# Loads moved from the first norm's block into the experts' block, and ScalarE's two tasks exchanged

## The chip, the cores and the metric

The kernel runs on all 8 cores of one Trainium2 chip, each with its own program run on its own data: two sequences of 1024 tokens, four cores to a sequence. The cores exchange nothing; each takes a whole sequence in and gives out two of its eight tiles of 128 tokens. The metric is the device time in microseconds (us) of the slowest core. Each core has five engines with queues of their own: TensorE (PE: matmuls; PEld: its weight loads), VectorE (DVE), ScalarE (ACT), GpSimd (POOL) and SyncE (SP), which here only issues DMAs.

## The reference

Six layers work on x (2 x 1024 x 256). The change touches the start: the first layer norm and the first mixture of experts.

```python
x = L0_attn_x
x = x + 0.5 * _L0_ffn_ref(_layernorm(x), gate_w, gate_b, w1, w2, w3, sw1, sw2, sw3)
x = x + _L0_attn_ref(_layernorm(x), ...)          # softmax attention
x = x + 0.5 * _L0_ffn_ref(_layernorm(x), ...)     # the same experts again
x = x + 0.5 * _L1_ffn_ref(_layernorm(x), ...)     # ternary weights
x = x + _L1_attn_ref(_layernorm(x), ...)          # squared attention
x = x + 0.5 * _L1_ffn_ref(_layernorm(x), ...)

def _L0_ffn_ref(x, gate_w, gate_b, w1, w2, w3, sw1, sw2, sw3):
    scores = sqrt(softplus(x @ gate_w.T))
    _, idx = top_k(scores + gate_b, 2)             # of 8 experts
    cw = one_hot(idx) * scores                     # combine weights
    y = sum over e: ((silu(x @ w1[e].T) * (x @ w3[e].T)) * cw[:, e]) @ w2[e].T
    return y + shared expert
```

## The kernel before

Every engine's work is written out by hand as a program of its own inside a Block. A Block ends with a barrier: each engine drains, reports, and starts on the next Block only when all five have reported. In the profile these drains and semaphores carry the line at which the block ends, 175 for the first norm's block.

`load_start` (line 114) has a small block of its own, in which SyncE issues half of x and two constants, and ScalarE the other half of x. It then returns a list `loads` of 34 further loads, in this order: w1 and w3 (both are called w in the profile, as is w2), with the semaphore `experts_loaded`; eight constants and gate weights (`gate_loaded`); sel and w2 (`down_loaded`); w_gate_up and w_proj, the raw weights of the ternary layer, of 2 and 1 MB (`raw_loaded`); and 20 weights and constants of the later layers (`late_loaded`).

`first_norm` (line 160) is the next block. SyncE issues the whole list (line 180). VectorE takes the statistics of x (156) and normalizes its eight tiles (206); TensorE turns them by 16 transposes into four PSUM banks (234), two for each half of the tokens; ScalarE copies each bank to the high part of x in fp16 (245), and VectorE subtracts that from the bank for the low part (216). Ahead of its high parts ScalarE runs `meanwhile`, which is `squares` of `moe_layer` (2133): w1 and w3 squared (2136, 128 x 3328 each), from which a bound for a scale is made later.

`experts` (line 550) is the block after. TensorE first takes the gate's scores (302), then 52 small matmuls on the squares (513), waits for `down_loaded`, and goes through the steps of the experts: for each of 13 chunks of hidden units and each half of the tokens eight matmuls (605), with silu on ScalarE (672) and the product on VectorE (690); a chunk is combined (615, 703), split into halves (661, 695) and multiplied by w2 (627) five to seven steps later. VectorE starts with a split of the gate's weights (292 to 296), then waits for the scores, sums them (319) and goes on with `Route.softplus`, the scale's bound (521 to 529) and the choice of the experts. SyncE has no program in this block.

Beside these steps, at step numbers given by `Beside`, work for later layers is placed: from step 5 on ScalarE casts a piece of w_gate_up (786), which waits for `raw_loaded` to reach 32, so for both raw weights; at step 21 TensorE rotates attention weights (1069), which waits for all late weights.

Of the kernel before, what the change touches and what calls it, by code (L numbers as in the profile page):

```python
# [20 lines left out]
E = 8  # L21
# [92 lines left out]
def load_start(k, dram, X, C, L, W, raws):  # L114

    k.x_loaded = [k.sem(f"x_loaded{n}") for n in range(NCH)]
    k.norm_loaded = k.sem("norm_constants_loaded")
    k.gate_loaded = k.sem("gate_weights_loaded")
    k.experts_loaded = k.sem("gate_and_up_weights_loaded")
    k.down_loaded = k.sem("down_weights_loaded")  # L120
    k.raw_loaded = k.sem("w_ffn_loaded")
    k.late_loaded = k.sem("late_weights_loaded")
    k.stored = k.sem("out_stored")
    xv = dram["x"].rearrange("b (i p) d -> p (b i) d", p=P)
    early = ("neghalf", "identf")
    with k.nc.Block() as block:

        def load_x(eng, n):
            tiles = slice(n * TPC, (n + 1) * TPC)
            eng.dma_start(X[:, tiles, :], xv[:, tiles, :]).then_inc(k.x_loaded[n], 16)  # L130

        @block.sync
        def _(sp):
            load_x(sp, 0)
            for name in early:
                sp.dma_start(C[name][:], dram[name]).then_inc(k.norm_loaded, 16)

        @block.scalar
        def _(act):
            load_x(act, 1)  # L140

    k.n_norm = len(early)
    gate = [C[n] for n in C if n not in early] + [W["gate_w"], W["gate_b"]]
    names = {id(t): n for n, t in {**C, **W, **L}.items()}
    groups = [([W["w1"], W["w3"]], k.experts_loaded), (gate, k.gate_loaded), ([W["sel"], W["w2"]], k.down_loaded)]
    loads = [(t[:], dram[names[id(t)]], sem) for tensors, sem in groups for t in tensors]
    k.n_gate = len(gate)
    loads += [(raw[:, :, :], dram[name], k.raw_loaded) for name, raw in raws]
    loads += [(t[:], dram[n], k.late_loaded) for n, t in L.items()]
    k.n_late = len(L)  # L150
    return loads


def token_stats(dve, stats, X, t, done):
# [5 lines left out]
def first_norm(k, X, PS, identf, neghalf, XH, XL, loads, meanwhile):  # L160

    nc = k.nc
    with ExitStack() as ctx:
        stats = k.stats[:, 0:TT, :]
        w = [k.sb(ctx, f"ln_w{i}", [P, TT], F32) for i in range(7)]
        mean, dif, m2, d2, v1, var, rstd = w
        XN = k.sb(ctx, "ln_xn", [P, 2, TPC, D], F32)
        stat_done = k.sem("stat_done")
        var_ready = k.sem("var_ready")
        rstd_ready = k.sem("rstd_ready")  # L170
        xn_ready = k.sem("xn_ready")
        xt_ready = k.sem("xt_ready")
        hi_ready = k.sem("hi_ready")
        evacuated = k.sem("evacuated")
        with nc.Block() as block:

            @block.sync
            def _(sp):
                for dst, src, loaded in loads:
                    sp.dma_start(dst, src).then_inc(loaded, 16)  # L180

            @block.vector
            def _(dve):
                for t in range(TT):
                    if t % TPC == 0:
                        dve.wait_ge(k.x_loaded[t // TPC], 16)
                    token_stats(dve, stats, X, t, stat_done)
                dve.wait_ge(stat_done, TT)
                dve.tensor_tensor(mean[:, :], stats[:, :, 1], stats[:, :, 4], ALU.add).then_inc(stat_done, 1)
                dve.tensor_tensor(dif[:, :], stats[:, :, 1], stats[:, :, 4], ALU.subtract).then_inc(stat_done, 1)  # L190
                dve.tensor_tensor(m2[:, :], stats[:, :, 2], stats[:, :, 5], ALU.add).then_inc(stat_done, 1)
                dve.wait_ge(stat_done, TT + 3)
                dve.tensor_scalar(mean[:, :], mean[:, :], 0.5, None, ALU.mult).then_inc(stat_done, 1)
                dve.tensor_tensor(d2[:, :], dif[:, :], dif[:, :], ALU.mult).then_inc(stat_done, 1)
                dve.tensor_scalar(v1[:, :], m2[:, :], 1.0 / D, LN_EPS, ALU.mult, ALU.add).then_inc(stat_done, 1)
                dve.wait_ge(stat_done, TT + 6)
                dve.scalar_tensor_tensor(out=var[:, :], in0=d2[:, :], scalar=0.25, in1=v1[:, :],
                                         op0=ALU.mult, op1=ALU.add).then_inc(var_ready, 1)
                dve.wait_ge(rstd_ready, 1)

                def normalize(n):
                    if n >= 2:
                        dve.wait_ge(xt_ready, KD * (n - 1))
                    for j in range(TPC):
                        t = TPC * n + j
                        dve.tensor_scalar(XN[:, n % 2, j, :], X[:, t, :], mean[:, t:t + 1], rstd[:, t:t + 1],
                                          ALU.subtract, ALU.mult).then_inc(xn_ready, 1)

                normalize(0)
                for n in range(NCH):  # L210
                    if n + 1 < NCH:
                        normalize(n + 1)
                    chunk = slice(n * CH, (n + 1) * CH)
                    for d in range(KD):
                        dve.wait_ge(hi_ready, KD * n + d + 1)
                        dve.tensor_tensor(XL[:, d, chunk], PS[:, KD * (n % 2) + d, 0:CH], XH[:, d, chunk],
                                          ALU.subtract).then_inc(evacuated, 1)

            @block.gpsimd
            def _(pool):  # L220
                pool.wait_ge(k.norm_loaded, 16 * k.n_norm)
                pool.wait_ge(var_ready, 1)
                pool.tensor_tensor(rstd[:, :], var[:, :], neghalf[:, 0:TT], ALU.pow).then_inc(rstd_ready, 1)

            @block.tensor
            def _(pe):
                pe.wait_ge(k.norm_loaded, 16 * k.n_norm)
                for n in range(NCH):
                    pe.wait_ge(xn_ready, TPC * (n + 1))
                    if n >= 2:  # L230
                        pe.wait_ge(evacuated, KD * (n - 1))
                    for d in range(KD):
                        for j in range(TPC):
                            mm = pe.transpose(PS[:, KD * (n % 2) + d, j * P:(j + 1) * P],
                                              XN[:, n % 2, j, d * P:(d + 1) * P], identf[:, :])
                        mm.then_inc(xt_ready, 1)

            @block.scalar
            def _(act):
                meanwhile(act)  # L240
                for n in range(NCH):
                    chunk = slice(n * CH, (n + 1) * CH)
                    for d in range(KD):
                        act.wait_ge(xt_ready, KD * n + d + 1)
                        act.activation(XH[:, d, chunk], PS[:, KD * (n % 2) + d, 0:CH],
                                       ACT.Copy).then_inc(hi_ready, 1)


class Route:
# [65 lines left out]
    def softplus(self, dve):  # L315

        f = {name: t[:, :, :] for name, t in self.T.items()}
        dve.wait_ge(self.scores_ready, 1)
        self.chain(dve, dve.tensor_reduce(f["sc"], self.G.rearrange("p t c e -> p t e c"), X_AX, ALU.add))
        self.chain(dve, dve.scalar_tensor_tensor(out=f["nab"], in0=f["sc"], scalar=-1.0, in1=f["sc"],  # L320
                                                 op0=ALU.mult, op1=ALU.min))
        dve.tensor_scalar(f["sp"], f["sc"], 0.0, None, ALU.max).then_inc(self.nab_ready, 1)
        self.chain(dve, dve.memset(self.CWT[:, :], 0.0))
        self.chain(dve, dve.memset(self.cw[:, :, E:E + 1], 1.0))

    def softplus_end(self, dve):
        f = {name: t[:, :, :] for name, t in self.T.items()}
# [219 lines left out]
        dve.reciprocal(self.inverse[:, :], self.scale[:, :]).then_inc(self.ready, 1)  # L547


def experts(k, X, PS, XH, XL, W, C, stat_done, beside, squared=None):  # L550

# [7 lines left out]
    with ExitStack() as ctx:  # L561
# [22 lines left out]
        STEPS = NCH * JC  # L584

        with nc.Block() as block:

            @block.gpsimd
            def _(pool):
# [1534 lines left out]
def moe_layer(k, X, PS, C, W, XH, XL, norm, beside, loads=()):  # L2124

    with ExitStack() as ctx:
        if not loads:
            experts(k, X, PS, XH, XL, W, C, norm.stat_done, beside)
        else:
            W2 = k.sb(ctx, "weight_squares", [P, 2, KD, JC * P], BF16)  # L2130
            squares_ready = k.sem("weight_squares_ready")
# [3 lines left out]
                    act.wait_ge(k.experts_loaded, 32)  # L2135
                    act.activation(W2[:, a, :, :], W[name][:, :, :], ACT.Square).then_inc(squares_ready, 1)

            first_norm(k, X, PS, C["identf"], C["neghalf"], XH, XL, loads, squares)
            experts(k, X, PS, XH, XL, W, C, norm.stat_done, beside, (W2, squares_ready))


def place_hidden_scale(beside, fs, squares, WQ, C, bank, proj):
# [243 lines left out]
```

## Time and profile before

| | us |
|---|---|
| median of 3 runs | 690.43 |
| lowest and highest | 689.77 and 690.87 |
| the profiled run, its own time | 690.98 |
| its span on the slowest core, core 6 | 689.0 |
| spans of cores 0 to 7 | 683.4, 687.9, 683.1, 683.8, 687.7, 683.3, 689.0, 685.9 |
| TensorE busy, share of the span | 559.4, 81% |
| VectorE | 468.5, 68% |
| ScalarE | 350.2, 51% |
| GpSimd | 194.7, 28% |

A span runs from a core's first to its last instruction. In forty equal slices of the span of core 6, TensorE is busy in tenths 1, 0, 8, 8 in the first four slices of 17.2 us, while DMA is busy 8, 9, 1, 0. TensorE's granted clock is given as a share of full speed: 1.00 is 2.4 GHz and 0.5 is 1.2 GHz.

### The profile page before, as it was taken

What the parts mean: (1) busy time and instruction counts of PE and PEld (TensorE: products, weight loads), DVE (VectorE), ACT (ScalarE), POOL (GpSimd) and SP (SyncE); (2) the same over time, 40 slices, a digit from 0 to 9 for tenths busy, and PEclk for the clock granted to TensorE, in tenths of its full rate; (3) what the DMA queues carried; (4) which work ended last, traced back from release to release, by engine and by line L of the source; (5) the groups of instructions that cost most, each with busy time, mean ns of one, the idle gap of its engine ahead of it and who ended that gap; (6) DMA issues with size and microseconds to landing.
All of it is one profiled execution on the core that took longest, in us unless ns stands there. A gap on an engine that the chain in (4) does not pass through costs nothing. (4 is left out here: it accounts for less than half of the span.)

```text
span 689.0 us, 9323 instructions; the slowest of 8 cores (683.1 to 689.0 us)
## 1 busy us (share of the span) xinstructions
PE 559.4 (81%) x3318; PEld 252.5 (37%) x3318; DVE 468.5 (68%) x907; ACT 350.2 (51%) x532; POOL 194.7 (28%) x206
## 2 busy tenths in 40 slices
PE   1088888879999999999987659989698839879956
PEld 1044445533312222222232325545455534333335
DVE  3178997858688999999943157999765671562224
ACT  1346652324146777777778143544255604467724
POOL 1014765440012332122332500475044550000003
PEclk9679999989559999999999779999999957999978
DMA  8910000000000000000000000000000000000000
GB/s 244 298 60 1 0 1 1 0 24 10 9 8 1 1 2 0 2 2 2 1 1 0 1 1 1 1 1 1 0 1 1 0 1 0 0 17 1 2 0 17
DMA packets 7314, 12.36 MB, mean 18 GB/s; under 512 B 2740, under 2 KB 5364, under 8 KB 7012
## 3 DMA queue, kind: packets, MB, share of 16 engines
q1 hardware_dynamic: 6740, 11.24, 5.4%
q10 hardware_dynamic: 528, 0.52, 0.3%
q8 instruction: 27, 0.44, 0.3%
q14 instruction: 19, 0.16, 0.1%
HBM read 11.43 MB, written 0.26 MB: 17 GB/s over the span
## 5 line engine op out<-in xcount | busy, mean ns | idle before, releaser
L1496 DVE TENSOR_REDUCE maxima<-banks 128x1 f32<-128x512 f32 x256 | 159.8, 684 | 19.0 <-PE banks L1322 18.5
L1469 ACT ACTIVATE pt<-banks 128x1024 f32<-128x1024 f32 x128 | 125.3, 1023 | 40.4 <-PE banks L1347 39.2
L1322 PE MATMUL banks<-k_stack,q_stack 48*128 48x512 f16 x256 | 88.5, 416 | 8.4 <-DVE o L1513 1.6
L605 PE MATMUL banks<-x_high,w 128*128 128x512 f16 x208 | 82.5, 397 | 3.3 <-DVE moe_s L690 3.3
L605 PE MATMUL banks<-x_low,w 128*128 128x512 f16 x208 | 82.2, 395 | 0.0
L1360 PE MATMUL banks<-pt,v_aug 128*32 128x512 f32 x512 | 70.6, 624 | 4.2 <-POOL pt L1575 3.6
L627 PE MATMUL banks<-w,moe_h_halves 128*128 128x256 bf16 x416 | 55.2, 277 | 15.6 <-DVE moe_h_halves L695 12.6
L1575 POOL TENSOR_TENSOR pt<-pt,mask_factor 128x512 f32<-128x512 f32 x32 | 40.5, 1265 | 97.1 <-ACT pt L1469 97.1
L1347 PE MATMUL banks<-q_stack,k_stack 58*128 58x512 f16 x256 | 65.4, 390 | 1.6 <-ACT pt L1469 1.6
L1322 PEld LDWEIGHTS banks<-k_stack,q_stack 48*128 48x128 f16 x256 | 19.6, 95 | 104.7 <-DVE maxima L1496 83.5
L672 ACT ACTIVATE moe_s<-banks 128x512 f32<-128x512 f32 x52 | 30.7, 595 | 48.8 <-PE banks L605 45.4
L627 PEld LDWEIGHTS banks<-w,moe_h_halves 128*128 128x128 f16 x416 | 39.2, 99 | 36.2 <-DVE moe_h_halves L695 21.5
L695 DVE TENSOR_TENSOR moe_h_halves<-moe_h,moe_h_halves 128x512 f16<-128x512 f32 x52 | 51.2, 984 | 1.2 <-ACT moe_h_halves L661 0.6
L661 ACT ACTIVATE moe_h_halves<-moe_h 128x512 f16<-128x512 f32 x52 | 32.6, 627 | 31.1 <-DVE moe_h L703 28.6
L690 DVE SCALAR_TENSOR_TENSOR moe_s<-banks,moe_scale,moe_s 128x512 f32<-128x512 f32 x52 | 38.5, 744 | 10.9 <-PE banks L605 6.7
L888 PE MATMUL banks<-x_high,wq_ternary 128*128 128x512 f16 (+1 forms) x96 | 34.1, 365 | 6.7 <-PEq L104 5.4
L703 DVE TENSOR_TENSOR moe_h<-banks,moe_s 128x512 f32<-128x512 f32 x52 | 35.4, 682 | 2.1 <-PE banks L615 1.7
L2071 ACT ACTIVATE pt<-banks 128x512 f32<-128x512 f32 x48 | 28.3, 598 | 12.4 <-PE banks L2030 11.4
L888 PE MATMUL banks<-x_low,wq_ternary 128*128 128x512 f16 (+1 forms) x96 | 34.1, 366 | 0.0
L959 POOL TENSOR_TENSOR ff_ss<-ff_ss,ff_sq 128x512 f32<-128x512 f32 (+1 forms) x21 | 26.3, 1251 | 21.8 <-ACT ff_sq L931 21.6
L996 DVE SCALAR_TENSOR_TENSOR ff_h<-banks,ffn_scale,ff_s 128x512 f32<-128x512 f32 (+1 forms) x24 | 15.9, 661 | 23.0 <-PE banks L888 22.5
L605 PEld LDWEIGHTS banks<-x_high,w 128*128 128x128 bf16 x208 | 21.0, 101 | 27.6 <-DVE moe_s L690 4.3
(313 smaller groups left out, 885.7 us busy)
## 6 DMA issues: line engine op xcount, KB each, us to landing
w<-in_w SPq DMA_DIRECT2D x3, 832.0 KB, 9.5
w_gate_up<-in_w_gate_up SPq DMA_DIRECT2D x1, 2048.0 KB, 14.9
w_proj<-in_w_proj SPq DMA_DIRECT2D x1, 1024.0 KB, 17.1
x<-in_x SPq DMA_DIRECT2D x1, 512.0 KB, 6.7
x<-in_x ACTq DMA_DIRECT2D x1, 512.0 KB, 8.1
wqk<-in_wqk SPq DMA_DIRECT2D x1, 512.0 KB, 13.4
copies<-in_copies SPq DMA_DIRECT2D x1, 512.0 KB, 6.0
stacks<-in_stacks SPq DMA_DIRECT2D x1, 512.0 KB, 6.0
```

The costliest lines, as they stand in the source:

```text
L605: mm = pe.matmul(PS[:, bank, :], w[:, d, cols], src[:, d, n * CH:(n + 1) * CH], start=(d == 0 and q == 0), stop=(d == 1 and q == 1))
L627: mm = pe.matmul(Y[:, j, :], HP[:, b, part, j * P:(j + 1) * P], W["w2"][:, c, :], start=(c == 0 and part == 0 and j % 2 == 0), stop=(c == ...
L690: dve.scalar_tensor_tensor(out=S[:, b, :], in0=PS[:, 2 + s % 2, :], scalar=hs.scale[:, c:c + 1], in1=S[:, b, :], op0=ALU.mult, op1=ALU.mul ...
L695: dve.tensor_tensor(HP[:, s % 2, 1, :], H[:, s % 2, :], HP[:, s % 2, 0, :], ALU.subtract).then_inc(halves_ready, 1)
L703: dve.tensor_tensor(H[:, s % 2, :], PS[:, 4, :], S[:, s % RING, :], ALU.mult).then_inc(h_ready, 1)
L888: mm = pe.matmul(PS[:, bank, 0:CH], GU[:, d, cols_at(off + c * P, P)], src[:, d, n * CH:(n + 1) * CH], start=(d == 0 and q == 0), stop=(d ...
L1322: pe.matmul(take("max", a), QS[rows, p, j * P:(j + 1) * P], KS[rows, (p // 2) % NKV, half * CH:(half + 1) * CH], start=True, stop=True).th ...
L1347: pe.matmul(PS[:, g, :], KS[rows, unit, st * P:(st + 1) * P], QS[rows, p, :], start=True, stop=True).then_inc(score_ready, 1)
L1360: mm = pe.matmul(PO[32 * g:32 * g + 32, :], VA[:, ev % NKV, st, :], PT[:, r % 2, g, :], start=(st == 0), stop=True, skip_group_check=True)
L1469: act.activation(PT[:, r % 2, heads, :], PS[:, heads, :], ACT.Exp).then_inc(exp_done, 1)
L1496: dve.tensor_reduce(M[:, p, cols_at(TPC * e + j, 1), half], PS[:, RING["max", a][0], :], X_AX, ALU.max).then_inc(max_done, 1)
L1575: pool.tensor_tensor(probs, probs, factor[:, :].unsqueeze(1).broadcast_to([P, GRP, P]), ALU.mult).then_inc(masked, 1)
```

## The change

The list of loads is cut in two behind w2. Its first 12 are issued in the first norm's block as before; the other 22 go to a new SyncE program in the experts' block. On ScalarE the four high parts of x come first and the two squares behind them. In `Route.softplus` two memsets, of the combine rows and of a column of ones, move ahead of the wait for the scores.

```diff
@@ load_start
-    return loads
+    first = sum(len(tensors) for tensors, _ in groups)
+    return loads[:first], loads[first:]
@@ first_norm
             def _(act):
-                meanwhile(act)
                 for n in range(NCH):
...
                                        ACT.Copy).then_inc(hi_ready, 1)
+                meanwhile(act)
@@ Route.softplus
         f = {name: t[:, :, :] for name, t in self.T.items()}
+        self.chain(dve, dve.memset(self.CWT[:, :], 0.0))
+        self.chain(dve, dve.memset(self.cw[:, :, E:E + 1], 1.0))
         dve.wait_ge(self.scores_ready, 1)
...
         dve.tensor_scalar(f["sp"], f["sc"], 0.0, None, ALU.max).then_inc(self.nab_ready, 1)
-        self.chain(dve, dve.memset(self.CWT[:, :], 0.0))
-        self.chain(dve, dve.memset(self.cw[:, :, E:E + 1], 1.0))
@@ experts
-def experts(k, X, PS, XH, XL, W, C, stat_done, beside, squared=None):
+def experts(k, X, PS, XH, XL, W, C, stat_done, beside, squared=None, loads=()):
...
         with nc.Block() as block:
+
+            @block.sync
+            def _(sp):
+                for dst, src, loaded in loads:
+                    sp.dma_start(dst, src).then_inc(loaded, 16)
@@ moe_layer
-            first_norm(k, X, PS, C["identf"], C["neghalf"], XH, XL, loads, squares)
-            experts(k, X, PS, XH, XL, W, C, norm.stat_done, beside, (W2, squares_ready))
+            first, rest = loads
+            first_norm(k, X, PS, C["identf"], C["neghalf"], XH, XL, first, squares)
+            experts(k, X, PS, XH, XL, W, C, norm.stat_done, beside, (W2, squares_ready), rest)
```

SyncE's queue around the end of the first norm's block, before (a branch is the end of a block's program; w_15 is w2):

```order
L180 DMA sel<-in_sel 128x1664
L180 DMA w_15<-in_w 128x3328
L180 DMA w_gate_up<-in_w_gate_up 128x4096
L180 DMA w_proj<-in_w_proj 128x2048
L180 DMA wq<-in_wq 128x512
...
L180 DMA stacks<-in_stacks 128x2048
L175 UNCONDITIONAL_BRANCH
```

and the same place after the change, where the line numbers are those of the changed kernel:

```order
L181 DMA sel<-in_sel 128x1664
L181 DMA w_15<-in_w 128x3328
L176 UNCONDITIONAL_BRANCH
L589 UNCONDITIONAL_BRANCH [waits barrier_Pool_Activation_PE_DVE_SP_release]
L592 DMA w_gate_up<-in_w_gate_up 128x4096
L592 DMA w_proj<-in_w_proj 128x2048
L592 DMA wq<-in_wq 128x512
...
L592 DMA stacks<-in_stacks 128x2048
L587 UNCONDITIONAL_BRANCH
```

The barrier between the two blocks now stands behind w2; 22 issues stand behind it.

ScalarE's queue in the first norm's block and on entering the experts' block, before (w_12 and w_13 are w1 and w3):

```order
L2136 ACT_TABLE_LOAD
L2136 ACTIVATE weight_squares<-w_12 128x3328 [waits gate_and_up_weights_loaded_166]
L2136 ACTIVATE weight_squares<-w_13 128x3328 [waits gate_and_up_weights_loaded_166]
L245 ACTIVATE x_high<-banks 128x512 [waits xt_ready_193] x4
L175 UNCONDITIONAL_BRANCH
L655 UNCONDITIONAL_BRANCH [waits barrier_Pool_Activation_PE_DVE_SP_release]
L309 ACTIVATE rt_ex<-rt_nab 128x64 [waits minus_magnitude_ready_227,down_weights_loaded_167]
```

and after:

```order
L245 ACT_TABLE_LOAD
L245 ACTIVATE x_high<-banks 128x512 [waits xt_ready_193] x4
L2142 ACTIVATE weight_squares<-w_12 128x3328 [waits gate_and_up_weights_loaded_166]
L2142 ACTIVATE weight_squares<-w_13 128x3328 [waits gate_and_up_weights_loaded_166]
L176 UNCONDITIONAL_BRANCH
L661 UNCONDITIONAL_BRANCH [waits barrier_Pool_Activation_PE_DVE_SP_release]
L310 ACTIVATE rt_ex<-rt_nab 128x64 [waits minus_magnitude_ready_227,down_weights_loaded_167]
```

The squares moved behind the high parts and are now the last work ahead of the barrier; the number of table loads is the same.

## Rows read from the trace of the kernel before

**Rows 1.** Spans and mean granted clock of the cores:

```profile
core 1: 687.9 us, clock 0.924
...
core 4: 687.7 us, clock 0.909
...
core 6: 689.0 us, clock 0.904
```

**Rows 2.** Timeline, core 6, SyncE's queue: start us, us, queue, line, issue:

```profile
11.81 0.49 SPq L180 DMA_DIRECT2D w<-in_w  x1
...
33.02 0.56 SPq L180 DMA_DIRECT2D stacks<-in_stacks  x1
```

**Rows 3.** Timeline, core 6, engines; in brackets the idle time before:

```profile
14.53 3.49 PE L234 MATMUL banks<-identf,ln_xn 128*128 128x128 f32 x16 [14.53 <-DVE ln_xn L206]
...
15.10 5.84 ACT L2136 ACTIVATE weight_squares<-w 128x3328 bf16<-128x3328 bf16 x2 [11.20 <-DMA w<-in_w]
...
20.85 2.04 ACT L245 ACTIVATE x_high<-banks 128x512 f16<-128x512 f32 x4
21.46 2.49 DVE L216 TENSOR_TENSOR x_low<-banks,x_high 128x512 f16<-128x512 f32 x4 [5.78 <-ACT x_high L245]
...
34.01 0.17 DVE L292 CAST gate_parts<-gate_w 128x16 bf16<-128x16 f32 x1 [10.06 <-PEq L175]
```

**Rows 4.** The tile w, core 6: from issue to landing of its three loads:

```profile
DMA to landing us min/median/max: 9.2/9.5/12.1
```

**Rows 5.** Line 175, core 6: drains, ns min/median/max, start us:

```profile
L175 ACTq DRAIN  x1: 4866/4866/4866, 18.1 to 18.1; - x1
...
L175 SPq DRAIN  x1: 122/122/122, 33.6 to 33.6; - x1
```

**Rows 6.** Timeline, core 4, transposes and the experts' first step:

```profile
15.54 3.65 PE L234 MATMUL banks<-identf,ln_xn 128*128 128x128 f32 x16 [15.54 <-DVE ln_xn L206]
...
33.20 0.17 DVE L292 CAST gate_parts<-gate_w 128x16 bf16<-128x16 f32 x1 [8.52 <-PEq L175]
```

**Rows 7.** Core 1: timeline of VectorE, and a window with its clock:

```profile
34.56 0.17 DVE L292 CAST gate_parts<-gate_w 128x16 bf16<-128x16 f32 x1 [10.71 <-PEq L175]
...
38.56 0.17 DVE L521 COPY moe_scale_tmp<-banks 128x13 f32<-128x13 f32 x1 [0.15 <-PE banks L513]
...
35.00:38.00 3.00, 2.37 (x75) 2.38 (x76) 1.93 (x9) 0.34 (x2) 0.00 (x0) 1.00 0.86 249
```

**Rows 8.** Timeline, core 6, VectorE from the scores to the bound:

```profile
36.15 0.36 DVE L319 TENSOR_REDUCE rt_sc<-banks 128x64 f32<-128x192 f32 x1 [0.84 <-PE banks L302]
...
37.05 0.48 DVE L323 MEMSET cwt<- 128x512 uint32 x1
...
37.61 0.07 DVE L324 MEMSET rt_cw<- 128x8 f32 x1
...
38.02 0.17 DVE L521 COPY moe_scale_tmp<-banks 128x13 f32<-128x13 f32 x1 [0.15 <-PE banks L513]
```

**Rows 9.** Windows, core 6; the last three columns: clock, DMA share, GB/s:

```profile
0.00:5.00 5.00, 0.00 (x0) 0.00 (x0) 0.00 (x0) 1.28 (x1) 0.20 (x4) 1.00 0.59 168
...
20.00:25.00 5.00, 0.00 (x0) 0.00 (x0) 2.49 (x4) 2.89 (x5) 0.00 (x0) 0.61 0.94 301
...
30.00:35.00 5.00, 0.00 (x0) 0.00 (x0) 0.85 (x6) 0.00 (x0) 0.00 (x0) 0.50 0.79 258
35.00:40.00 5.00, 4.92 (x92) 3.55 (x93) 3.54 (x18) 1.54 (x2) 0.84 (x1) 0.50 0.53 175
```

**Rows 10.** Timeline, core 6: what waits for raw and late weights:

```profile
52.24 0.62 ACT L786 ACTIVATE wq_ternary<-w_gate_up 128x512 bf16<-128x512 f32 x1
...
110.95 1.03 PE L1069 MATMUL banks<-rope_q,wq 128*128 128x256 f32 x4
```

**Rows 11.** DMA queues, core 6, 36 to 38 us: packets, MB, share:

```profile
q8 instruction: 1, 0.02, 4.3%
```

**Rows 12.** DMA issues, core 6: KB, us to landing:

```profile
ones<-in_ones SPq DMA_DIRECT2D x1, 0.5 KB, 7.0
```

## The prediction

> **What bounds the kernel now.** I read the spans of all cores first: the time is set by the slowest core, core 6 at 689.0 us, with cores 1 and 4 close below it [rows 1]. The page's run took 690.98 us, so 1.98 us lie around the span, and it stands 0.55 us above the median of 690.43 us. Most of the span is work in which TensorE and VectorE hold each other up; the change touches only the first 45 us of it, so I read that stretch in order of time. On SyncE's queue all loads but the first four stand in one row: the last that the experts need (the third w, which is w2) is issued at 11.81 us for 0.49, the rest follow it, and the last of all goes out at 33.02 [rows 2]. In the same block the engines are done far earlier: TensorE has turned x by 18.0, ScalarE squares two weights from 15.10 and then makes the high parts until 22.9, VectorE's low parts end at 23.95, and then VectorE does nothing until 34.01, for 10.06 us (the two columns of its next row) [rows 3]. The releaser named there is the block's end. The rows of line 175 tell who was late at it: ScalarE's drain was over at 22.97, SyncE's, which took 0.12 us, only at about 33.75 [rows 5]. So each core waits some 10 us for a queue to finish issuing transfers that nobody needs yet, and the way into the experts is what ends last there. That SyncE's drain took 0.12 us although its last loads were still moving says that only the issuing is waited for, not the landing.
>
> **Part 1, the loads.** 22 DMA issues leave this block and go to the SyncE program of the experts' block; twelve remain, the last ending at 12.3 us. SyncE is then the first to arrive, and the block ends with its slowest engine. With this part alone that would be VectorE at 23.95; from SyncE's drain (33.75) to VectorE's next start (34.01) it took 0.26 us, so the experts would start at 24.2, a gain of 9.8 us on core 6. What the experts wait for at their start has landed by then: the three w took 9.5 us in the median and 12.1 at most from issue to landing [rows 4], which puts w2 at 21.3, at the latest 23.9; nothing that stands ahead of it moves.
>
> **Part 2, ScalarE's order.** The four high parts (2.04 us, 0.5 each) now come before the two squares (5.84 us) [rows 3]. The high parts are paced by the 16 transposes, which end at 14.53 + 3.49 = 18.0; the last high part starts 0.1 later, and the squares 0.5 after that, at 18.6. They end at 24.4. Before, ScalarE worked without a gap from 15.10 to 22.9; now it idles between high parts, and ends 1.5 us later. VectorE's low parts, which trailed it, are then done at about 19.4 and trail no more. With ScalarE's 0.08 to its drain and the same 0.26, the experts start at 24.77. So this part costs 0.5 us of what the first gives. Core 6 gains 34.01 - 24.77 = 9.24 us, and ends at 679.8.
>
> The other cores don't all gain this. Core 4 has its x later: transposes from 15.54 for 3.65 us, and its wait was shorter, to 33.20 [rows 6]. By the same steps: 19.19 + 0.1 + 0.5 + 5.84 + 0.08 + 0.26 = 25.97, a gain of 7.2 us, from 687.7 to 680.5. Core 1, if its transposes are no later than core 4's, starts by 25.97 in place of 34.56 [rows 7], gains 8.6 and ends at 679.3 or less. Core 4 therefore becomes the slowest by a small margin, and the span falls from 689.0 to 680.5: 8.5 us.
>
> **Part 3, the two memsets.** They took 0.48 and 0.07 us behind the gate's scores, and now stand before them [rows 8]. Ahead of the scores VectorE is idle for 0.84 us, from 35.31 to 36.15, so they fit: they cost nothing. They win nothing either: behind them, the first copy of the scale bound (38.02) waited 0.15 us more for TensorE's 52 small matmuls. With that cover gone they would cost their 0.55 us. From the block's start to that copy core 6 takes 4.01 us at a granted clock of 0.5, core 1 takes 4.00 (34.56 to 38.56) at 1.00 [rows 7 to 9]: this stretch isn't paced by TensorE's clock, so a different clock after the shorter pause changes nothing. Value taken: 0.
>
> **What the moved loads meet.** They start at 24.8 instead of 12.3 and run beside the experts. Two waits can meet them. The first is the cast of w_gate_up on ScalarE, which waits for both raw weights (3.15 MB) and stands at 52.24 [rows 10], hence at 43.0 after. With two issues and a start-up of 1.5 us in all, they flow from 26.3. At 301 GB/s (20 to 25 us [rows 9]) they have landed after 10.5 us, at 36.8; at 258 GB/s (30 to 35 us) at 38.5. Slack: 4.5 to 6 us. The second is TensorE's wait for all late weights, at 110.95 [rows 10], 102 after: 20.7 us of issues, as in [rows 2], and 7 us to land, as the small load of [rows 12] took, end at about 52.5. No cost. Slower work from traffic isn't to be seen either: the small VectorE steps took 0.17 us each, the copy of the bound at 38.02 as the split of gate_w at 34.01, while DMA still had a share of 0.53 [rows 3, 8, 9]. So the cost is taken as 0, bounded by the rivals below.
>
> Sum: 690.98 - 8.5 = 682.5 for a run like the page's, and 690.43 - 8.5 = 681.9 for the median. Everything behind the experts' start only shifts. What does not shift with it is the granted clock, which falls and rises in stretches of its own; core 6 had 0.904 in the mean and core 1 0.924, with spans 1.1 us apart [rows 1]. One core's luck with it moves the slowest by 1 to 3 us either way.
>
> **Rivals.** (a) *Code refills wait behind the loads.* At the experts' start an instruction packet came at 36 to 38 us, inside the window in which DMA still had a share of 0.53 [rows 9, 11], and no engine stopped visibly. After the change the refills of the first 23 us of the experts all fall under a DMA share near 1. A small load that stood in the busy queues (ones, 0.5 KB) took 7.0 us to land [rows 12]; a refill that took as long, with an engine out of code, costs up to 7 us once: 688.9, and half of it 685.4. Against it: the packet that came beside the loads before cost nothing. The Trainium skill (Runtime: NRT & Kernel Launch, Instruction fetch mechanics) says that the sequencer fetches the next block of code by a DMA queue of its own while it runs the current one, mostly hidden, but that a taken branch out of the fetched window stalls; by the first half the time is the 681.9 above, by the second this rival. The trace agrees with the first: the branch into the experts' block, taken at a DMA share of 0.79 [rows 9], cost no more than 0.26 us.
>
> (b) *The raw weights come late.* At 168 GB/s, the lowest of the busy windows (0 to 5 us, with its start-up in it [rows 9]), 3.15 MB take 18.7 us and land at 45.0, 2 us after the cast wants them. ScalarE then holds its queue, the next silu and so the product: 683.9.
>
> (c) *Slower than before.* The same wait, but with the experts' own traffic cutting the loads to a third of 258 GB/s: 86 GB/s, 36.6 us, landed at 62.9, the cast 19.9 us late: 681.9 + 19.9 = 701.8. The sign turns where the wait eats the 8.5 us, at a landing after 51.5, which is 3.15 MB / 25.2 us = 125 GB/s. No window of busy loads is as low.
>
> (d) *The move does nothing*, since the block would still wait for loads in flight. The last of them, w2, would have to land after 24.4; SyncE's drain of 0.12 us speaks against any such wait. It could give 690.4.
>
> **How the numbers follow.** Forecast 0.84, (a) 0.07, (b) 0.05, (c) 0.02, (d) 0.02. The forecast's own spread is the clock's 1 to 3 us, and the 0.7 us between cores 4 and 6; with (b) and the mild half of (a) the range is 678.5 to 685.5. What a measurement can tell from no change is about 0.2%, 1.4 us: faster 0.96, same 0.02 ((d)), slower 0.02 ((c)).
>
> **What would show it.** Right: on core 6 the first step of the experts (split of gate_w) at 24 to 25.5 us, with ScalarE's drain the last of the block; high parts at 15.6 to 18.7 and squares from 18.6; the memsets in the gap before the scores with the copy of the bound still 4.0 us after the block's start; SyncE's 22 issues from 24.8 to about 45; the cast at 43 with no wait for DMA. Wrong: an idle ScalarE before the cast with w_gate_up as releaser (b), gaps without a releaser on TensorE between 25 and 48 us (a), or an experts' start still at 33 (d). More than 4.0 us from the block's start to the copy of the bound would mean that the loads slow the engines.

## The result and the profile after

| | before | after |
|---|---|---|
| median, us | 690.43 | 681.88 |
| ratio, 95% interval | | 0.9872 (0.9853 to 0.989) |
| the profiled run, its own time | 690.98 | 681.88 |
| span of the slowest core | 689.0 (core 6) | 680.0 (core 4) |
| experts' first step on VectorE, mean of 8 cores | 33.65 | 25.08 |
| first product, mean of 8 cores | 43.93 | 35.35 |

The kernel is 1.3% faster; the interval stands for 7.6 to 10.1 us. Some executions, of whichever kernel, are some per cent longer at a lower clock on one die and are left out here and below, while three with only two cores slowed are counted (699.5 us of the kernel before, beside the last four experiments; 695.2 with the raw weights last; 685.2 with the scores ahead) and shift the ratios by up to 0.2%, the medians by less than 0.4 us. The last two rows are the starts of the split of gate_w (line 292 before, 293 after) and of the first product (690 and 696): both moved by 8.6 us, and the time by 8.55 us between the medians. With single runs from 679.5 to 683.0 us that close an agreement is in part luck. The cores' spans, answering to [rows 1]:

```profile
core 1: 677.5 us, clock 0.928
...
core 4: 680.0 us, clock 0.913
...
core 6: 675.9 us, clock 0.920
```

Core 4 is the slowest in this run, at 680.0. It is so by little: in two further runs of the same kernel cores 7 and 1 were. The same stretch as [rows 3], core 6:

```profile
14.00 3.65 PE L235 MATMUL banks<-identf,ln_xn 128*128 128x128 f32 x16 [14.00 <-DVE ln_xn L207]
15.12 0.60 ACT L245 ACTIVATE x_high<-banks 128x512 f16<-128x512 f32 x1 [11.22 <-PE banks L235]
...
17.68 0.60 ACT L245 ACTIVATE x_high<-banks 128x512 f16<-128x512 f32 x1 [0.26 <-PE banks L235]
18.18 5.83 ACT L2142 ACTIVATE weight_squares<-w 128x3328 bf16<-128x3328 bf16 x2
18.31 0.69 DVE L217 TENSOR_TENSOR x_low<-banks,x_high 128x512 f16<-128x512 f32 x1 [0.16 <-ACT x_high L245]
24.26 0.33 SPq L592 DMA_DIRECT2D w_gate_up<-in_w_gate_up  x1
24.31 0.17 DVE L293 CAST gate_parts<-gate_w 128x16 bf16<-128x16 f32 x1 [5.31 <-PEq L176]
```

ScalarE waits 0.26 us for each bank of the transposes, then squares until 24.0, and the experts begin 0.3 us behind that. VectorE's wait for the block's end has shrunk from 10.06 to 5.31 us; all of it but the 0.3 us of the barrier is now ScalarE's squares. The drains of that block on core 4 (answering to [rows 5]; duration in ns, start in us) name the last one:

```profile
L176 SPq DRAIN  x1: 122/122/122, 12.6 to 12.6; - x1
...
L176 ACTq DRAIN  x1: 6351/6351/6351, 18.6 to 18.6; - x1
L176 DVEq DRAIN  x1: 725/725/725, 19.3 to 19.3; - x1
```

SyncE is through at 12.7 us, VectorE at 20.0, ScalarE at 24.95. Core 4 from its transposes to the bound, answering to [rows 6] and [rows 8]:

```profile
14.94 3.65 PE L235 MATMUL banks<-identf,ln_xn 128*128 128x128 f32 x16 [14.94 <-DVE ln_xn L207]
...
25.25 0.17 DVE L293 CAST gate_parts<-gate_w 128x16 bf16<-128x16 f32 x1 [5.31 <-PEq L176]
...
26.60 0.48 DVE L319 MEMSET cwt<- 128x512 uint32 x1
...
27.16 0.07 DVE L320 MEMSET rt_cw<- 128x8 f32 x1
...
27.46 0.36 DVE L322 TENSOR_REDUCE rt_sc<-banks 128x64 f32<-128x192 f32 x1 [0.24 <-PE banks L303]
...
29.25 0.17 DVE L522 COPY moe_scale_tmp<-banks 128x13 f32<-128x13 f32 x1 [0.88 <-PE banks L514]
```

The memsets stand in the gap ahead of the scores, of which 0.24 us are left. The copy of the bound still comes 4.00 us after the block's start; what VectorE saved behind the scores turned into a longer wait there, 0.88 us instead of 0.15. Windows of core 4, answering to [rows 9] (last three columns: clock, DMA share, GB/s):

```profile
15.00:20.00 5.00, 3.58 (x16) 3.18 (x16) 3.85 (x8) 3.17 (x5) 0.00 (x0) 1.00 0.59 226
20.00:25.00 5.00, 0.00 (x0) 0.00 (x0) 0.00 (x0) 4.95 (x2) 0.00 (x0) 0.74 0.00 0
25.00:30.00 5.00, 3.68 (x89) 3.10 (x90) 3.16 (x17) 1.54 (x2) 0.00 (x0) 0.50 0.47 164
30.00:35.00 5.00, 4.39 (x15) 1.49 (x12) 3.73 (x18) 3.66 (x6) 2.43 (x1) 0.74 0.98 298
35.00:40.00 5.00, 3.66 (x17) 1.67 (x18) 4.21 (x13) 1.70 (x4) 0.00 (x0) 1.00 0.96 280
```

DMA now stands still from 20 to 25 us, and is full from 30 to 45 (a share of 1.03 from 40 to 45). The moved loads and the step that waits for the raw weights, core 4: first the timeline, then the landing times of the issues (KB, us from issue to landing):

```profile
25.20 0.33 SPq L592 DMA_DIRECT2D w_gate_up<-in_w_gate_up  x1
...
25.57 0.43 SPq L592 DMA_DIRECT2D w_proj<-in_w_proj  x1
...
40.96 0.60 SPq L592 DMA_DIRECT2D stacks<-in_stacks  x1
...
43.48 0.62 ACT L792 ACTIVATE wq_ternary<-w_gate_up 128x512 bf16<-128x512 f32 x1
```

```profile
w_gate_up<-in_w_gate_up SPq DMA_DIRECT2D x1, 2048.0 KB, 11.1
w_proj<-in_w_proj SPq DMA_DIRECT2D x1, 1024.0 KB, 13.9
```

w_proj landed at 25.57 + 13.9 = 39.5 us, 4.0 us before the cast, which has no wait of its own ahead of it. On the eight cores that margin was 3.4 to 6.8 us.

### The profile page after: what moved, and what is told of

Read it like the earlier page. It is cut to its first block and busy times, and to the rows that moved or that the text cites. A ratio compares the mean times of both kernels' runs of the same rounds, so it can differ in the third digit from the quotient of the medians.

```text
span 680.0 us, 9307 instructions; the slowest of 8 cores (675.2 to 680.0 us)
## 1 busy us (share of the span) xinstructions
PE 555.8 (82%) x3302; PEld 252.2 (37%) x3318; DVE 469.6 (69%) x907; ACT 350.6 (52%) x532; POOL 194.3 (29%) x206
## 5 line engine op out<-in xcount | busy, mean ns | idle before, releaser
L1366 PE MATMUL banks<-pt,v_aug 128*32 128x512 f32 x512 | 69.1, 611 | 5.0 <-POOL pt L1581 4.4
L696 DVE SCALAR_TENSOR_TENSOR moe_s<-banks,moe_scale,moe_s 128x512 f32<-128x512 f32 x52 | 38.5, 743 | 10.9 <-PE banks L611 6.7
L1002 DVE SCALAR_TENSOR_TENSOR ff_h<-banks,ffn_scale,ff_s 128x512 f32<-128x512 f32 (+1 forms) x24 | 15.9, 661 | 21.9 <-PE banks L894 21.3
## 6 DMA issues: line engine op xcount, KB each, us to landing
w_proj<-in_w_proj SPq DMA_DIRECT2D x1, 1024.0 KB, 13.9
```

The lines of the kernel that those rows point to most:

```text
L696: dve.scalar_tensor_tensor(out=S[:, b, :], in0=PS[:, 2 + s % 2, :], scalar=hs.scale[:, c:c + 1], in1=S[:, b, :], op0=ALU.mult, op1=ALU.mul ...
L1366: mm = pe.matmul(PO[32 * g:32 * g + 32, :], VA[:, ev % NKV, st, :], PT[:, r % 2, g, :], start=(st == 0), stop=True, skip_group_check=True)
```

## The experiments

Seven kernels and the changed one once more were run, four at a time on one chip, each beside the kernel before. Where a ratio is given it is against that. The first four ran on another chip than the last four, and the changed kernel stood beside the last four only, so a difference between two groups is less sure than one within a group. The theory is that of the prediction: the block's end is set by its slowest engine, and what lies behind it only shifts.

**The loads alone.** The list is split as in the change, with ScalarE's order and the memsets as before:

```diff
             def _(act):
+                meanwhile(act)
                 for n in range(NCH):
...
-                meanwhile(act)
@@ Route.softplus: the two memsets stand behind nab_ready again
```

> The list of loads is split as in the change; ScalarE's order and the memsets stay as they were. Theory (the block's end is set by the slowest engine, and everything behind it only shifts): ScalarE and VectorE end the block as in the kernel before, at 22.9 and 23.9 us on core 6, so the experts start at 23.0 to 25.0 us on every core, 0.8 to 1.3 us earlier than in the changed kernel, and the time is 681.0 to 682.0 us, a ratio to the kernel before of 0.986. Rival 1 (ScalarE's new order is what brings the gain): experts' start near 34 us, time 690. Rival 2 (the new order is needed for part of it): slower than the changed kernel's 682.4 by 1 us or more.

Measured: 0.9855 (0.9839 to 0.987), median 680.4 us. The experts start at 22.6 to 24.9 us, 23.78 in the mean. Core 5, its timeline:

```profile
15.21 5.84 ACT L2142 ACTIVATE weight_squares<-w 128x3328 bf16<-128x3328 bf16 x2 [11.35 <-DMA w<-in_w]
...
21.57 2.48 DVE L217 TENSOR_TENSOR x_low<-banks,x_high 128x512 f16<-128x512 f32 x4 [5.47 <-ACT x_high L246]
24.37 0.18 DVE L293 CAST gate_parts<-gate_w 128x16 bf16<-128x16 f32 x1 [0.32 <-PEq L176]
```

VectorE ends the block and waits 0.32 us for it. On all eight cores the experts start 9.16 us behind the first square, so in this order the start follows the landing of w1 and w3. The loads bring the whole gain; ScalarE's new order takes 1.3 us of it back at the experts' start (25.08 against 23.78). In the time the difference points the same way, by about 1 us, but the two intervals overlap; the starts show it, the ratios alone do not.

**ScalarE's order and the memsets alone.** All 34 loads stay in the first block:

```diff
             def _(act):
-                meanwhile(act)
                 for n in range(NCH):
...
+                meanwhile(act)
@@ Route.softplus: the two memsets ahead of the wait for the scores
```

> ScalarE's new order and the moved memsets alone; all 34 loads stay in the first norm's block. Theory: SyncE still ends that block at 33 to 34.7 us, so the order is hidden and the experts start as before; the memsets fit into the wait for the scores; time 690.4, ratio 1.000 within 0.002. Rival: high parts earlier or memsets off the chain give 0.5 us or more by themselves: ratio 0.999 or below, and the copy of the scale's bound comes less than 3.9 us after the block's start.

Measured: 0.9997 (0.9986 to 1.0008). Its slowest core, core 1, timeline:

```profile
32.90 0.73 SPq L180 DMA_DIRECT2D stacks<-in_stacks  x1
34.05 0.17 DVE L292 CAST gate_parts<-gate_w 128x16 bf16<-128x16 f32 x1 [13.72 <-PEq L175]
...
38.04 0.17 DVE L521 COPY moe_scale_tmp<-banks 128x13 f32<-128x13 f32 x1 [0.88 <-PE banks L513]
```

VectorE is done earlier and waits 13.72 us instead of some 10. The bound still comes 3.99 us after the start. Neither edit does anything as long as SyncE's queue is last.

**The raw weights last.** In the changed kernel w_gate_up and w_proj are issued behind the 20 late loads, so that the cast must wait:

```diff
-    loads += [(raw[:, :, :], dram[name], k.raw_loaded) for name, raw in raws]
     loads += [(t[:], dram[n], k.late_loaded) for n, t in L.items()]
+    loads += [(raw[:, :, :], dram[name], k.raw_loaded) for name, raw in raws]
```

> The changed kernel, with w_gate_up and w_proj issued last among the 22 moved loads instead of first, so that the cast of w_gate_up waits for them: the price of the wait that rivals (b) and (c) named. Last loads land at 46 to 50 us in the changed kernel, the cast wants them at 43.5. Theory: ScalarE stands 4 to 6 us at the cast, the silu behind it is late by as much, and the time rises by 3.5 to 6 us over the changed kernel, to 686 to 688. Rival (slack in the experts takes the wait up): rises by less than 1.5 us.

Measured: 0.9995 (0.9977 to 1.0013), median 689.8 against 690.6 of the kernel before: the gain is gone, or all of it but 0.8 us. Who waited for whom between 40 and 60 us on core 3, its slowest (us in total, times, longest):

```profile
ACT wq_ternary L792 <- DMA w_proj<-in_w_proj: 8.7, 1, 8.7
DVE moe_s L696 <- ACT moe_s L678: 8.1, 1, 8.1
```

ScalarE stood 7.4 to 8.7 us on the eight cores, 7.9 in the mean, the product behind it 8.1 on core 3, and the time lost is 7.9 us between the medians (689.8 less 681.9) or 8.5 by the ratios (0.9995 less 0.9872, of 690.6). So the wait costs its full length; nothing in the experts takes it up. Most of it is plain order: on core 3 w_proj is issued at 37.42 us in place of 26.09, 11.3 us later, against a margin of 3.4. The expectation had gone by the 46 to 50 us at which the last loads land in the changed kernel, and here they landed at 50.5 to 53, because the loads were slower. The window of 30 to 35 us on core 3 of this kernel:

```profile
30.00:35.00 5.00, 4.98 (x15) 1.70 (x13) 3.74 (x18) 3.62 (x6) 2.43 (x1) 1.00 0.68 170
```

The same window of the changed kernel's core 3:

```profile
30.00:35.00 5.00, 5.00 (x14) 1.79 (x13) 3.72 (x18) 3.62 (x6) 2.43 (x1) 1.00 1.00 293
```

With the small loads first the queue moved 170 GB/s, and 293 with the two large ones first. The 20 issues took 0.3 to 0.8 us each on core 3, one 1.5, and the DMA had a share of only 0.68; that it was the issuing that held it is the likely reading, which no run separates from the size of the loads. That the raw weights lead the moved list is worth nearly the whole gain.

**One square first.** w1 and w3 get semaphores of their own, and ScalarE squares w1 ahead of the high parts, w3 behind them:

```diff
             def _(act):
+                meanwhile(act, 0)
                 for n in range(NCH):
...
-                meanwhile(act)
+                meanwhile(act, 1)
@@ moe_layer
-            def squares(act):
-                for a, name in enumerate(("w1", "w3")):
-                    act.wait_ge(k.experts_loaded, 32)
...
+            def squares(act, a):
+                act.wait_ge(k.experts_loaded[a], 16)
```

> The changed kernel with w1 and w3 on semaphores of their own: ScalarE squares w1 as soon as w1 has landed (about 12.1 us), before the high parts, and w3 behind them. Theory (ScalarE's last square sets the block's end, and each us there is a us of the whole): the block ends 2.9 us earlier, experts' start 21.3 to 23.2 us, time 679.5. Rival (w1 lands no earlier than 15 us, or something else ends the block next): experts' start above 24 us, time 681.5 to 682.5.

Measured: 0.9843 (0.9827 to 0.9859), median 679.7. The experts start at 21.3 to 23.5, 22.43 in the mean. Core 6, timeline:

```profile
11.70 2.98 ACT L2142 ACTIVATE weight_squares<-w 128x3328 bf16<-128x3328 bf16 x1 [7.80 <-DMA w<-in_w]
...
15.46 0.60 ACT L246 ACTIVATE x_high<-banks 128x512 f16<-128x512 f32 x1 [0.78 <-PE banks L235]
...
18.51 2.97 ACT L2142 ACTIVATE weight_squares<-w 128x3328 bf16<-128x3328 bf16 x1
...
21.79 0.17 DVE L294 CAST gate_parts<-gate_w 128x16 bf16<-128x16 f32 x1 [2.44 <-PEq L176]
```

The first square is over before the first bank is turned, so it costs nothing. On core 0, where w1 landed late, it ends at 16.08 us and holds the first high part up, but the second square begins no later for it (4.03 us behind the first transpose, on core 6 4.18). The start comes 2.6 us earlier than in the changed kernel. It follows the landing of x: statistics begin at 7.34 us on core 6 and at 9.06 on core 7, and the experts 1.7 us apart as well.

**The cut ten loads later.** w_gate_up to bv stay in the first block, twelve loads go beside the experts:

```diff
-    first = sum(len(tensors) for tensors, _ in groups)
+    first = sum(len(tensors) for tensors, _ in groups) + 10
```

> The changed kernel with the list cut ten loads later: w_gate_up, w_proj, wq, wk, wv, rope_q, rope_k, bq, bk and bv stay in the first norm's block, the other 12 go beside the experts. SyncE then ends the block's issues at about 19 us, still ahead of ScalarE at 24 to 26, and the raw weights start to move 12 us earlier. Theory (only the way to the block's end matters; the traffic beside the experts costs nothing): experts' start at 24.2 to 26.1 us as in the changed kernel, 4.00 us from it to the copy of the bound, ratio to the kernel before 0.987, the same as the changed kernel's within 0.002. Rival (refills of code or the cast pay for the traffic beside the experts): 1 us or more faster than the changed kernel.

Measured: 0.9862 (0.9804 to 0.992), median 682.2; the changed kernel beside it on the same chip, with

> The changed kernel once more, beside the others on one chip, for the comparison with them: experts' start 24.2 to 26.1 us, time 682, ratio to the kernel before 0.987.

gave 0.9851 (0.9792 to 0.991), median 681.3. The experts start at 25.17 in the mean against 25.10, and the copy of the bound 4.00 us later in both. Windows of core 1, its slowest, across the start of the experts (25.41 us):

```profile
20.00:25.00 5.00, 0.00 (x0) 0.00 (x0) 0.10 (x1) 5.00 (x2) 0.00 (x0) 0.71 0.94 305
25.00:30.00 5.00, 3.52 (x89) 2.97 (x90) 3.03 (x16) 1.52 (x3) 0.00 (x0) 0.50 0.96 312
```

The DMA is full on both sides of the start, where in the changed kernel it stood still, and yet the stretch to the first product is the same 10.27 us. With the raw weights in 12 us earlier nothing is won: beside the experts the traffic costs nothing that these runs can tell, as long as it lands in time.

**The gate's steps ahead.** On top of one square first, VectorE's seven steps on gate_w move from the start of the experts' block to the end of its work in the first:

```diff
@@ first_norm, VectorE, behind the low parts
+                split_gate(dve)
@@ experts, VectorE
-                if squared is not None:
-                    route.split_gate(dve)
...
                 route.softplus(dve)
```

> The kernel with one square first (w1 squared before the high parts), and in it VectorE's seven steps on the gate's weights moved from the start of the experts' block to the end of its work in the first norm's block, where it waits for ScalarE. Theory (every step between the block's end and the first product is on the path): the copy of the bound comes 2.95 us after the block's start instead of 4.00, the first product 9.2 instead of 10.27 after it, the time falls by 1.0 us against the kernel with one square first, to 678.6. Rival (something else in that stretch, GpSimd's power or the waits for w2, holds): less than 0.4 us.

Measured: 0.9806 (0.976 to 0.9853), median 678.6. Core 0, its slowest, timeline of VectorE:

```profile
18.99 0.17 DVE L2152 CAST gate_parts<-gate_w 128x16 bf16<-128x16 f32 x1
...
21.66 0.48 DVE L321 MEMSET cwt<- 128x512 uint32 x1 [1.39 <-PEq L176]
...
24.44 0.17 DVE L524 COPY moe_scale_tmp<-banks 128x13 f32<-128x13 f32 x1 [0.88 <-PE banks L516]
30.70 1.41 DVE L696 SCALAR_TENSOR_TENSOR moe_s<-banks,moe_scale,moe_s 128x512 f32<-128x512 f32 x2
```

From the block's first step to the copy it takes 2.78 us (4.00 before), to the first product 9.04 (10.27). The first step, now a memset, comes 0.44 us behind ScalarE's last square instead of 0.30, so from that square to the first product 1.1 us are gained (9.48 for 10.57). The medians say 1.1 us too (678.6 for 679.7); the ratios say 2.5, but the two kernels ran on different chips and the intervals overlap.

**The scores ahead too.** TensorE's 32 matmuls of the gate's scores follow the low parts in the first block:

```diff
@@ first_norm, TensorE, behind the transposes
+                pe.wait_ge(evacuated, KD * NCH)
+                scores(pe)
@@ experts, TensorE
-                route.scores(pe, XH, XL)
+                if squared is None:
+                    route.scores(pe, XH, XL)
```

> As the kernel with the gate's steps ahead, and TensorE's 32 matmuls of the gate's scores also moved to the end of the first norm's block, behind the low parts. Theory: the copy of the bound comes 2.1 us after the block's start, the first product 8.3 us after it, the time is 677.7, 1.9 us under the kernel with one square first. The cast of w_gate_up then stands 1.9 us nearer to the block's start, and the raw weights land 14 to 15 us after it: it may wait up to 0.5 us on the late cores. Rival: TensorE ends the scores after ScalarE's last square and the block ends later by 0.5 us or more, which eats half of it.

Measured: 0.9808 (0.974 to 0.9876), median 676.8, the lowest of all. Core 2, timeline:

```profile
20.99 0.20 PE L2171 MATMUL banks<-gate_parts,x_high 128*128 128x24 bf16 x2 [2.42 <-DVE gate_parts L2159]
...
22.51 0.48 DVE L323 MEMSET cwt<- 128x512 uint32 x1 [1.39 <-PEq L176]
...
24.43 0.17 DVE L526 COPY moe_scale_tmp<-banks 128x13 f32<-128x13 f32 x1 [0.34 <-PE banks L518]
```

The scores run from 21.0 to 22.0, while ScalarE still squares w3 (19.10 to 22.07), and delay no one on this core; the copy comes 1.92 us after the start. From the last square to the first product it takes 8.62 us, 0.9 less than in the run before. The rival shows on core 7 alone: there x comes early and w1 late, TensorE's drain is over at 21.4 and ScalarE's at 21.1, so TensorE ends the block, by 0.3 us. The cast did not wait for the raw weights; they landed 1.5 to 4.6 us ahead of it. Together:

| kernel | experts' start, mean | first product, mean | median | ratio |
|---|---|---|---|---|
| before | 33.65 | 43.93 | 690.2 to 690.6 | 1 |
| changed | 25.08 | 35.35 | 681.9, 681.3 | 0.9872, 0.9851 |
| loads alone | 23.78 | 34.05 | 680.4 | 0.9855 |
| one square first | 22.43 | 32.70 | 679.7 | 0.9843 |
| gate's steps ahead | 22.24 | 31.27 | 678.6 | 0.9806 |
| scores ahead too | 22.23 | 30.39 | 676.8 | 0.9808 |

From row to row the median falls with the first product: 13.5 us earlier in the last row, and 13.4 to 13.8 us of time. Step by step the two agree only within 1 us or so: the last step moves the first product by 0.9 us and the median by 1.8. The ratios of the last two rows, with intervals of 0.5 and 0.7% to either side, cannot order them.

## Why the prediction was right, and where it was not

- **What bounds the start.** Right. With SyncE's queue shortened the wait for the block's end fell at once, and nothing else in the block had to change (loads alone).
- **Part 1, the loads alone** were to start the experts at 24.2 on core 6: 23.53 there in that run, in which the eight cores lay at 22.6 to 24.9. The step itself held: 9.16 us from the first square to the experts, where the sum had 9.1 (24.2 less 15.10); w1 and w3 landed 0.7 us earlier in that run.
- **Part 2, ScalarE's order.** The steps of the sum hold on the two cores for which they were made: the experts start 10.31 us after the first transpose on cores 4 and 6 (25.25 less 14.94, 24.31 less 14.00), where I had 10.43 and 10.24. The 24.77 of core 6 came out as 24.31 because its transposes began 0.5 us earlier in this run. Its price was too small: I named 0.5 us, worked out on core 6 alone, where the runs show 1.3 us in the mean of the cores (25.08 against 23.78). In the trace of before the squares began 0.57 us behind the first transpose on core 6, and 1.5 us ahead of it on core 3: where x is the late one, squares first fill the wait for it. The sum itself was made with core 4 and so did not suffer.
- **The slowest core.** Core 4 at 680.5 was measured at 680.0, but this was no more than one run's order; cores 7 and 1 were last in others. The 8.5 us were the span of core 6 less that of core 4, two different cores: for core 4's own start I had a gain of 7.2 us and it moved by 7.95 (33.20 to 25.25), for core 6's 9.24 and it moved by 9.70. That 8.5 agrees with the 8.57 us of the mean start is therefore in part luck. It isn't all luck: the same steps made for all eight cores, with their transposes in the trace of before, give 8.3 us in the mean.
- **Part 3, the memsets.** Right: 4.00 us to the copy of the bound before, after and in the run of these edits alone, within 0.01.
- **The raw weights' landing** was put at 36.8 to 38.5 us on core 6, and w_proj landed there at 36.8 (issued at 24.64, 12.2 us). On the later cores it took longer: 39.5 on core 4 and 40.6 on core 3. On core 4 the term that was too small is the start-up: nothing moved until 27.3 us, 2.1 after the first issue where I had 1.5, and of what then moved until 39.5, at 292 GB/s, some 0.4 MB belonged to the loads behind. SyncE's last issue was at 41 us and not at about 45. Neither touched the time, since 3.4 us of margin were left at the least, of the 4.5 to 6.
- **Rival (a), code refills.** It didn't happen. The queues of core 4 from 31 to 34 us (packets, MB, share) have the refill beside nearly full load traffic:

```profile
q1 hardware_dynamic: 59, 0.94, 93.6%
q8 instruction: 1, 0.02, 2.8%
```

and TensorE's matmuls of that time follow each other as before, every 0.43 us at half clock and every 0.22 at full, with no gap of their own. The Trainium skill (Runtime: NRT & Kernel Launch, Instruction fetch mechanics) says that such a fetch is mostly hidden, and the trace agrees: the 10.27 us from the block's start to the first product are the same as before (34.01 to 44.29 us on core 6), at a load share of 93.6% here. The branch into the experts' block met no traffic in the changed kernel, where the DMA stood still; with the cut ten loads later it was taken at a share of 0.94, and the first step came 0.31 us behind the last square all the same.
- **Rivals (b) and (c).** Their condition never held, but their mechanism is real and their price was right: a late raw weight costs its full wait, 7.9 to 8.5 us of time for 7.4 to 8.7 us of waiting. With the cast released at 50.5 to 53 us the time was back near that of before, as the sign was to turn at a landing after 51.5. What I had not seen is how near it is: it needs no slow DMA, only the two large loads at the end of the list.
- **The spread.** The single runs of the changed kernel lay from 679.5 to 683.0 us, inside the range of 678.5 to 685.5.

## What to carry to other kernels

A block that ends with a barrier waits for the engine that merely issues loads just as for one that computes; count the issues that stand behind the last load needed, and move them past the barrier. Then put the load that is wanted first at the head of the moved list, and ask which engine ends the block next: each of its steps that another engine can do in its wait, or that fits into an earlier wait, is worth most of its length on such a start-up path (here 1.1 us for seven steps of 1.3 us on VectorE, 0.9 for the 1.0 us of the scores). Order the steps of a queue by when their inputs land on all cores, not on the one that happens to be slowest in one profile.

## What the runs showed of the hardware

A list of 20 mostly small loads, issued ahead of the large ones, moved 170 GB/s between 30 and 35 us, where the list with the large ones first moved 293. And the block's end itself is cheap: 0.26 to 0.32 us from the last engine's finish to the next block's first step, with load traffic or without, and 0.44 where VectorE's first step is the memset.
